# Gate and up products with the weights as the standing operand, and the rotary half's loop written out, in an attention and mixture-of-experts kernel

## The edit

G is turned round: the gate and up weights are the standing (first) operand and the tokens move, so that h comes out with its 128 hidden features on the partitions, as Y wants it. For the shared expert both tiles move in one product of 256 columns. For a routed pair the two blocks have different experts, so each product moves 128 columns. The step H goes, with its bank of the ring, its buffer and its slot; its factor 0.5 goes into the slot weights of the routed pairs and into the addition of the shared expert's result. The loop of the rotary half is written out on every engine but SyncE, whose loop of weight loads stays.

```diff
@@ guests_of, ring_of
-            if slot == 6 + i:
+            if slot == 5 + i:
                 found.append(("Y", r))
-        if rs and slot == 5:
-            found.append(("H", rs[0]))
         return found
...
-        g = [guests_of(n, slot) for slot in range(8)]
-        return g[1] + over_from(n) + g[2] + out + g[3] + g[4] + own + g[5] + [("Z", n)] + g[6] + g[7]
+        g = [guests_of(n, slot) for slot in range(7)]
+        return g[1] + over_from(n) + g[2] + out + g[3] + g[4] + own + [("Z", n)] + g[5] + g[6]
@@ windows
-            for n in range(-2, START):
-                step(n, None)
-            with eng.Fori(0, GA - 1) as it:
-                for n in range(START, START + GS):
-                    step(n, it)
-            for n in range(START + (GA - 1) * GS, UNITS):
+            for n in range(-2, UNITS):
                 step(n, None)
@@ TensorE, guest
-                    for j in range(2):
-                        for k in range(KD):
-                            tok = (2 * r + j) * P
-                            lhs = x2T[:, k, tok:tok + P] if r < SHARED else xbT[:, r % 2, k, j * P:(j + 1) * P]
-                            rhs = sgu[:, k, :] if r < SHARED else wgu[(r - SHARED) % 3][:, j, k, :]
-                            m = pe.matmul(dst[:, j * 2 * P:(j + 1) * 2 * P], lhs, rhs, start=j == 0 and k == 0,
-                                          stop=j == 1 and k == KD - 1, skip_group_check=True)
-                elif kind == "H":
-                    rs = pairs_of(MOE + (ch[1] - SHARED) // 2 if ch[1] >= SHARED else DENSE + ch[1])
-                    kept(pe, ("G", rs[-1]))
-                    for i, r in enumerate(rs):
-                        for j in range(2):
-                            m = pe.transpose(dst[:, (2 * i + j) * P:(2 * i + j + 1) * P], hb[:, r % 2, j, :], ident[:, :])
+                    if r < SHARED:
+                        for w in range(2):
+                            for k in range(KD):
+                                m = pe.matmul(dst[:, w * 2 * P:(w + 1) * 2 * P], sgu[:, k, w * P:(w + 1) * P],
+                                              x2T[:, k, 2 * r * P:(2 * r + 2) * P], start=w == 0 and k == 0,
+                                              stop=w == 1 and k == KD - 1, skip_group_check=True)
+                    else:
+                        for w in range(2):
+                            for j in range(2):
+                                for k in range(KD):
+                                    m = pe.matmul(dst[:, (2 * w + j) * P:(2 * w + j + 1) * P],
+                                                  wgu[(r - SHARED) % 3][:, j, k, w * P:(w + 1) * P],
+                                                  xbT[:, r % 2, k, j * P:(j + 1) * P], start=w == 0 and j == 0 and k == 0,
+                                                  stop=w == 1 and j == 1 and k == KD - 1, skip_group_check=True)
                 else:
                     r = ch[1]
-                    kept(pe, ("H", r - r % 2 if r >= SHARED else r))
+                    kept(pe, ("G", r))
                     for j in range(2):
-                        m = pe.matmul(dst[:, j * D:(j + 1) * D], hT[:, r % 2, j, :],
+                        m = pe.matmul(dst[:, j * D:(j + 1) * D], hb[:, r % 2, j, :],
...
@@ TensorE, step: the guests of slot 5 now come after attend(n, it)
...
@@ ScalarE, guest G
-                    g = src[:, :].rearrange("p (j c) -> p j c", j=2)[:, :, 0:P]
+                    g = src[:, 0:2 * P].rearrange("p (j c) -> p j c", j=2)
@@ VectorE, guest, silu, times_up, slot_meta
-                elif kind == "H":
-                    ve.wait_ge(j_mm, CHUNK[ch] + 1)
-                    both = src[:, :].rearrange("p (s j c) -> p s j c", s=2, j=2)
-                    if ch[1] < SHARED:
-                        ve.tensor_scalar(hT[:, ch[1] % 2], both[:, 0], 0.5, None, ALU.mult).then_inc(taken[BANK[ch]], 1)
-                    else:
-                        ve.tensor_scalar(hT, both, 0.5, None, ALU.mult).then_inc(taken[BANK[ch]], 1)
...
-                    ve.tensor_tensor(tiles, src[:, :].rearrange("p (t d) -> p t d", t=2), tiles,
-                                     ALU.add).then_inc(taken[BANK[ch]], 1)
+                    ve.scalar_tensor_tensor(out=tiles, in0=src[:, :].rearrange("p (t d) -> p t d", t=2), scalar=0.5,
+                                            in1=tiles, op0=ALU.mult, op1=ALU.add).then_inc(taken[BANK[ch]], 1)
...
-                fetch(ve.tensor_tensor(cwj[:, h], cwj[:, h], xb[:, :, :, D + 1 + TOPK:ROW], ALU.mult))
+                fetch(ve.scalar_tensor_tensor(out=cwj[:, h], in0=cwj[:, h], scalar=0.5, in1=xb[:, :, :, D + 1 + TOPK:ROW],
+                                              op0=ALU.mult, op1=ALU.mult))
```

More of the change, by code:

```diff
@@ L270, in attention_pair_moe_kernel @@
         PW = 2 * KD * 2 * P + 2 * D
-        late_t = sb("late", 2 * PW + 4 * P + 4 * P + 4 * ROW + KD * NT * P + KD * 2 * P + D + NT * ROW)
+        late_t = sb("late", 2 * PW + 4 * P + 4 * ROW + KD * NT * P + KD * 2 * P + D + NT * ROW)
         idx_t = sb("dest", NT * TOPK, i32)
@@ L279, in late @@
             return late_t[:, took[0] - cols:took[0]]
-        w0_t, w1_t, hb_t, hT_t, xb_t = late(PW), late(PW), late(4 * P), late(4 * P), late(4 * ROW)
+        w0_t, w1_t, hb_t, xb_t = late(PW), late(PW), late(4 * P), late(4 * ROW)
         x2T_t, ws_t, rows_t2 = late(KD * NT * P), late(KD * 2 * P + D), late(NT * ROW)
@@ L332, in attention_pair_moe_kernel @@
         hb = hb_t.rearrange("p (s j c) -> p s j c", s=2, j=2)
-        hT = hT_t.rearrange("p (s j c) -> p s j c", s=2, j=2)
         GU = 2 * KD * 2 * P
@@ L1021, in step @@
                         project(ch, it)
+                    attend(n, it)
                     guests(n, 5)
-                    attend(n, it)
-                    guests(n, 6)
                     if nxt:
                         turn_probs(n + 1, 0, it)
-                    guests(n, 7)
+                    guests(n, 6)
                     if nxt:
@@ L1232, in step @@
                         squares(accA, vt_t[:, 0:D], 2, range(NT))
-                    guests(n, 6)
+                    guests(n, 5)
                     if nxt:
                         probs_hi(n + 1, 0, it)
-                    guests(n, 7)
+                    guests(n, 6)
                     if nxt:
@@ L1498, in step @@
                         chunk(ch, it)
-                    guests(n, 5)
                     for ch in chs[1:2]:
@@ L1503, in step @@
                     z_part(n, it)
-                    guests(n, 6, 7)
+                    guests(n, 5, 6)
                     if nxt:
@@ L1589, in silu @@
                         r = ch[1]
-                        both = bR[BANK[ch]][:, :].rearrange("p (j c) -> p j c", j=2)
+                        both = bR[BANK[ch]][:, :].rearrange("p (w j c) -> p w j c", w=2, j=2)
                         ve.wait_ge(th_done, r + 1)
-                        ve.scalar_tensor_tensor(out=hb[:, r % 2], in0=hb[:, r % 2], scalar=1.0, in1=both[:, :, 0:P],
+                        ve.scalar_tensor_tensor(out=hb[:, r % 2], in0=hb[:, r % 2], scalar=1.0, in1=both[:, 0],
                                                 op0=ALU.add, op1=ALU.mult).then_inc(s_done, 1)
@@ L1599, in times_up @@
                         r = ch[1]
-                        both = bR[BANK[ch]][:, :].rearrange("p (j c) -> p j c", j=2)
+                        both = bR[BANK[ch]][:, :].rearrange("p (w j c) -> p w j c", w=2, j=2)
                         ve.wait_ge(s_done, r + 1)
-                        ve.tensor_tensor(hb[:, r % 2], both[:, :, P:2 * P], hb[:, r % 2],
+                        ve.tensor_tensor(hb[:, r % 2], both[:, 1], hb[:, r % 2],
                                          ALU.mult).then_inc(taken[BANK[ch]], 1)
```

## The program it belongs to

```python
x = L0_attn_x
xn = layernorm(x)
x = x + attention(xn, W_Q, W_K, W_V, W_O, b_Q, b_K, b_V, b_O) + ffn(xn, ...)
# ffn: rotary attention with 16 query heads and 4 key/value heads of 128, then
xn = rmsnorm(x, ln2_w)
probs = softmax(xn @ gate_w.T)
sel = top 4 of (probs + bias_e) among 32 experts;  cw = normalised probs of sel
g, u = xn @ weg[e], xn @ weu[e]              # 256 -> 128
moe_y = sum over e of (silu(g) * u * cw[e]) @ wed[e]      # 128 -> 256
shared = silu(xn @ wsg) * (xn @ wsu) @ wsd
ffn = x + moe_y + shared
```

## Baseline

| | |
|---|---|
| time, median of 3 | 825.27 us (822.76 to 826.56) |
| the profiled execution | 829.81 us, span 827.7 us |
| TensorE products busy | 754.8 us, 91% of the span, 4431 instructions |
| TensorE weight loads busy | 666.4 us, 81% |
| VectorE busy | 572.8 us, 69% |
| ScalarE, GpSimd busy | 477.1 us, 480.1 us, 58% each |
| chain that ended last | PE 62%, DVE 17%, issue 9%, ACT 7% |

### Its profile

How to read it: one execution, slowest core, us unless ns; L and a number is a source line. 1 busy time by engine, 2 the same in 40 slices (tenths; PEclk the granted TensorE clock), 3 DMA queues, 4 the chain that set the end, 5 groups by cost and what they waited for, 6 DMA issues and landing times.

```text
span 827.7 us, 15040 instructions
## 1 busy us (share of the span) xinstructions
PE 754.8 (91%) x4431; PEld 666.4 (81%) x4431; DVE 572.8 (69%) x1729; ACT 477.1 (58%) x1178; POOL 480.1 (58%) x559
## 2 busy tenths in 40 slices
PE   1899998999899999988969875999999999999995
PEld 1678887888888888977858764888888888889884
DVE  5877878797787877768778753656666666666575
ACT  3776776677677765555434431465555655555551
POOL 3679676676767684234232578356555765655453
PEclk9999999999999999999999998899999999999998
DMA  5000000000101199201000333257796777667543
GB/s 162 26 15 27 14 27 14 19 19 13 40 25 29 35 316 260 64 10 38 18 26 1 110 104 105 85 141 164 182 226 136 191 173 167 135 157 170 117 83 101
DMA packets 103632, 77.54 MB, mean 94 GB/s; under 512 B 6966, under 2 KB 102410, under 8 KB 103562
## 3 DMA queue, kind: packets, MB, share of 16 engines
q1 hardware_dynamic: 92378, 63.32, 27.0%
q0 software_dynamic: 10752, 12.74, 9.3%
q10 hardware_dynamic: 432, 0.67, 0.3%
HBM read 51.88 MB, written 24.82 MB: 93 GB/s over the span
## 4 chain that ended last, share of the span: by engine, by line
PE 62%; DVE 17%; issue 9%; ACT 7%; POOL 2%; DMA 1%; another core or an unknown queue 1%; DVEq 0%; SPq 0%; POOLq 0%; ACTq 0%
PE j L811 15%; PE ob L811 10%; PE s L811 8%; PE zb L811 7%; PE t L943 6%; ACT probs L1092 4%; PE ob L893 3%; PE j L893 3%; DVE probsT L1348 2%; DVE probs L1333 2%; PE j L905 2%; PE zb L905 2%; POOL probs L680 1%; PE s L928 1%; DMA acc_b<-in_L_attn_x_dram 1%
## 5 line engine op out<-in xcount | busy, mean ns | idle before, releaser
L680 POOL TENSOR_SCALAR probs<-probs,inv_sum 128x128 f32<-128x128 f32 (+3 forms) x256 | 148.6, 592 | 194.1 <-DVE inv_sum L1339 190.0
L1092 ACT ACTIVATE probs<-probs,neg_max 128x128 f32<-128x128 f32 (+3 forms) x256 | 143.0, 559 | 141.6 <-DVE neg_max L1333 119.4
L811 PE MATMUL s<-k_heads,q_heads 128*128 128x256 f32 (+2 forms) x576 | 142.6, 369 | 6.7 <-DVE neg_max L1333 6.2
L1333 DVE CUSTOM_DVE_ANT_0 probs<-s,mask 128x128 f32<-128x128 f32 (+3 forms) x256 | 120.4, 485 | 22.9 <-PE s L811 9.2
L702 POOL DMA_INDIRECT moe_sum_dram<-late,slot_tokens x64 | 101.4, 1584 | 47.4 <-ACT late L1166 34.4
L1348 DVE TENSOR_TENSOR probsT<-t,probsT 128x384 fp32r<-128x384 f32 (+2 forms) x192 | 101.4, 548 | 13.0 <-ACT probsT L1099 11.5
L1099 ACT ACTIVATE probsT<-t 128x384 fp32r<-128x384 f32 (+2 forms) x192 | 90.0, 487 | 31.0 <-PE t L943 26.4
L811 PEld LDWEIGHTS s<-k_heads,q_heads 128*128 128x128 f32 x576 | 94.1, 193 | 15.3 <-DVE neg_max L1333 11.0
L943 PE MATMUL t<-ident,probs 128*128 128x128 f32 x640 | 96.1, 278 | 9.9 <-POOL probs L680 6.6
L943 PEld LDWEIGHTS t<-ident,probs 128*128 128x128 f32 x640 | 76.6, 143 | 19.7 <-issue 8.0
L811 PE MATMUL zb<-probsT,v_heads 128*128 128x512 f32 (+2 forms) x324 | 67.9, 355 | 6.1 <-DVEq L1720 4.7
(11 more groups left out here) (246 smaller groups left out, 1565.6 us busy)
## 6 DMA issues: line engine op xcount, KB each, us to landing
x_slots_dram<-mask SPq DMA_DIRECT2D x1, 8480.0 KB, 41.6
late<-x_slots_dram SPq DMA_DIRECT2D x32, 265.0 KB
late<-in_L_ffn_weg_dram SPq DMA_DIRECT2D x64, 128.0 KB
late<-in_L_ffn_weu_dram SPq DMA_DIRECT2D x64, 128.0 KB
late<-in_L_ffn_wed_dram SPq DMA_DIRECT2D x64, 128.0 KB
moe_sum_dram<-mask SPq DMA_DIRECT2D x2, 1152.0 KB, 6.9
raw_qk<-in_L_ffn_wq_dram SPq DMA_DIRECT2D x16, 128.0 KB, 2.2
raw_o<-in_L_ffn_wo_dram SPq DMA_DIRECT2D x8, 256.0 KB
```

The lines of the kernel that those rows point to most:

```text
L680: pool.tensor_scalar(piece, piece, rinv[:, u % 2, i:i + 1], 1.0, ALU.mult, ALU.mult).then_inc(p_norm, 1)
L811: m = pe.matmul(dst, lhs(a), rhs(b), start=first and i == 0, stop=last_ and i == 2, skip_group_check=skip)
L1092: act.activation(piece, piece, ACT.Exp, bias=nmax[:, u % 2, i:i + 1], scale=-1.0, accum_out=rsum[:, u % 2, i:i + 1]).then_inc(e_done, 1)
L1333: ve.tensor_tensor_reduce(pr[:, u % 2, P_OFF[i]:P_OFF[i] + width], bS[i % 2][:, 0:width], mask_t[:, S - width:S], INV_SCALE, BIG, ALU.add, ...
```

## Timing with the edit

New time over old: 0.9841, so faster.

| | before | after |
|---|---|---|
| median of 4 | 824.01 us (822.70 to 826.56) | 811.10 us (810.57 to 812.26) |
| ratio | | 0.9841, 95% interval 0.9811 to 0.9871 |
| profiled execution, span | 827.7 us | 808.8 us |

The two profiled spans differ by 18.9 us, the medians by 12.9 us: the profiled execution of before (829.81 us) was slower than its median.

The account below looks back on a forecast made before the run. TensorE's work, almost without gaps in the rotary half and the sixteen routed windows, was taken to set the end. The sum was 825.3 - 6.3 - 7.0 - 1.5 = 810.5 us; predicted 811 us, between 804 and 819.

Parts of the forecast that it names:

- the loop's jumps: Rotary half: four windows with a jump take 38.45 us against 35.32 without; removing two jumps saves 2 x 3.13 = 6.3 us.
- the transposes of h: Sixteen routed windows: taking four transposes, 0.44 us on the chain per window, off TensorE saves 7.0 us.
- the shared expert's windows: VectorE's scaling copy of h stands on the chain there (0.33 and 0.44 us); removing four such saves about 1.5 us.
- the pace of the loop's body: Rotary half: written-out code was expected to run like looped windows without a jump, 35.32 us per four.
- the turned products cost nothing: Routed pairs' gate and up: 16 products of 128 columns take 1.74 us, eight of 256 took 1.73; no change.
- The strongest way to the other side: Gate and up products: each load blocks 190 ns, 32 pairs give back 42 us, about 852 us; slower was given 0.05.
- the pace read from another piece of the same kernel: Router's 32 float32 products of 32 columns, each with its own load, took 0.109 us each; loads need not cost more.

## Looking back

### Why the prediction was right

The kernel became faster because VectorE no longer stalls about 2.1 us at each of the two places where the rotary loop jumped back, because each looped window runs about 0.12 us quicker written out (34.85 in place of 35.32 us per four), and because four transposes per routed window left TensorE, which is busy without gaps there (0.30 us a window). The prediction was 811 us, by 6.3 us for the loop's jumps, 7.0 us for the transposes of h and 1.5 us in the shared expert's windows; 811.1 us were measured against 824.0 us before (ratio 0.9841, 0.9811 to 0.9871). Two terms of the sum were mis-sized, in opposite directions: the loop written out alone brought 7.7 us, where 6.3 stood in the sum, and the standing weights alone 6.2 us, where 8.5 stood. The mechanism was right in the main; that the sum came so close is in part luck, since the two errors nearly cancel.

**The loop.** The prediction took the two jumps as the whole gain, 3.13 us each, and let written-out windows run at the pace of the loop's body. With the loop written out alone the kernel took 817.4 us against 825.2 us, and the rotary stretch 254.7 us in place of 264.0 us. Those 9.2 us are more than the medians differ, as the traced execution of before was slow; with standing weights in both, the stretch took 262.8 us with the loop and 254.9 us without it, 7.9 us and not 6.3. The missing part is the body: four windows take 34.85 us written out and 35.32 us looped. With the loop kept on TensorE, ScalarE and GpSimd but written out on VectorE the stretch took 255.8 us, with the loop on VectorE alone 261.9 us, so nearly all of it is VectorE's loop.

At each jump VectorE stood about 2.1 us until the next pass's first instruction, and TensorE waited for its first masked scores. Four windows with a jump took 37.52 us where the granted clock stayed at 1.00, and 38.45 and 38.49 us where it fell to 0.96 in the mean of the stretch: 2.2 us over a stretch without a jump, and 3.2 us with the clock's fall on top. The Trainium skill, "Advanced Engine Details and Errata", section "Control Flow Timing", gives about 108 ns for a compare-and-branch. In the trace VectorE's branch takes 0.06 us and the stall behind it some twenty times the page's figure, so the stall is not the price of the branch itself.

The stall does not belong to a jump as such. A loop of two passes at the same place stalled at its one jump (2.41 us), the same loop begun one pass later did not (four windows with the jump 35.40 us), and three passes with VectorE's code moved back by 200 instructions stalled at neither jump (35.43 and 35.37 us). Moved so, the rotary stretch took 257.3 us: of the 7.9 us that writing out gains over the unmoved loop (262.8 to 254.9), 5.5 us are stalls that moving the code removes as well, and 2.4 us stay with the looped windows. What goes with the place is the loading of code: each of the seven stalls in these traces holds one 8 KB transfer on a queue of instructions, 0.3 us after VectorE fell idle, and the three jumps without a stall have none; the moved loop ran its last two passes without any, where the unmoved one had ten. So VectorE most likely waits at the jump for code that is no longer at hand. That it waits for this very transfer is not recorded, and why the loop's code stays loaded at one place and not at the other is open. The extra increment behind each wait, put back into the written-out kernel, made four windows 34.99 us, a third of the body's difference; the waits against registers are a guess for the rest.

**The transposes of h.** The prediction took 0.44 us per routed window for what the four transposes give back. With the standing weights alone fifteen routed windows took 247.4 us in place of 251.3, and 246.8 in the whole change: 0.30 us a window, 4.8 us over sixteen, not 7.0. The step that was off is that the turned products cost nothing: a pair's sixteen products of 128 columns take 1.78 us where eight of 256 took 1.73, 0.10 us for two pairs; the last 0.04 us are spread over other pieces.

**The weight loads.** The strongest way to the other side was that each load of the standing weights would block for its recorded 190 ns and make the kernel slower, 852 us. The loads are still recorded with 192 ns and the products with 275, but they come every 0.111 us: recorded durations overlap, and the pace read from another piece of the same kernel (32 router products in 3.49 us, 0.109 each) was the right number. The Trainium skill, "TensorE: Matmul & The Clock Gate", section "Back-to-back issue gap", says that the spacing is set by load and product together, pipelined. The trace agrees with it as to the pipelining, at 0.111 us for a float32 instruction of 128 columns.

**The shared expert's windows.** The 1.5 us that the prediction gave for VectorE's scaling copy of h, taken off the chain there, are neither shown nor refuted. From the router to the first routed product two traces with the copy took 137.7 and 135.8 us, and eight without it between 133.7 and 135.9 us: the gain is of the size of the spread.

### What to carry to other kernels

A jump's cost is found by comparing a stretch with it and one without, and by asking which engine stands at it: here it was one engine of the four that looped, and moving its code took away two thirds of what the loop cost in its stretch. Where an engine waits for nothing that the profile shows, count the transfers of instructions in that time. What a weight load costs is its pace in a run of loads, not the length of its bar: a small product elsewhere in the same trace gives that pace before anything is built. Where an engine works without gaps, what is taken off it comes back in full, but count the products that were reshaped along with it.

### What the runs showed of the hardware

The same loop on VectorE stalls about 2.1 us at its jump or not at all, by where its code lies (0 against 200 instructions further on). Each of the seven stalls traced holds one 8 KB transfer of instructions, starting 0.3 us into the stall; the three jumps without a stall hold none. TensorE, ScalarE and GpSimd looped as well, and no stall of this size appeared when they alone did: 255.8 us for the rotary stretch against 254.9 us with no loop. Two hundred semaphore increments at the start of VectorE's code delayed the first attention product by 13.1 us (54.44 against 41.32), where 0 to 4 us had been expected from VectorE's wait for its input.
